# A graph layer and a selective-scan layer on eight cores: the core's own block scanned mid-way, gate products and input terms moved to GpSimd

**Profile.** The page is one execution under the profiler, slowest core; times in us unless marked ns, Lnnn a source line. Parts: engine busy times, 40 slices in busy tenths (PEclk is TensorE's granted clock), DMA queues, the critical chain, the costliest instruction groups (busy, mean ns, idle before and its releaser), DMA issues.

```text
span 371.6 us, 5398 instructions; the slowest of 8 cores (359.5 to 371.6 us)
## 1 busy us (share of the span) xinstructions
PE 304.1 (82%) x1504; PEld 260.3 (70%) x1504; DVE 236.0 (64%) x499; ACT 185.3 (50%) x343; POOL 93.3 (25%) x150
## 2 busy tenths in 40 slices
PE   0298997889998999798898959088429998999995
PEld 0287876668986878587776837075218887899995
DVE  1689789503464555959596883798598844366552
ACT  0575311120162757666775858186772721967350
POOL 1566676650101010101010000000058004952000
PEclk9999999989999999999999996777557888888887
DMA  7999999403000303030301103003000000000000
GB/s 180 286 326 337 345 338 345 161 2 113 0 2 1 116 3 116 1 118 0 117 3 54 63 0 118 0 2 116 4 2 0 1 0 2 1 2 0 2 3 33
DMA packets 6913, 30.77 MB, mean 83 GB/s; under 512 B 856, under 2 KB 1632, under 8 KB 4704
## 3 DMA queue, kind: packets, MB, share of 16 engines
q1 hardware_dynamic: 6448, 29.90, 24.2%
q10 hardware_dynamic: 432, 0.49, 0.7%
HBM read 29.86 MB, written 0.52 MB: 82 GB/s over the span
## 4 chain that ended last, share of the span: by engine, by line
PE 40%; DVE 20%; issue 12%; DMA 9%; SPq 8%; ACT 7%; POOL 2%; DVEq 1%; ACTq 0%; POOLq 0%
PE ps L64 14%; DMA arena<-adj_t 9%; PE ps L640 8%; PE ps L774 7%; DVE ps L1322 5%; SPq L445 5%; PE ps L751 3%; PE ps L731 3%; DVE arena L1308 3%; SPq L444 3%; PE ps L854 2%; DVE arena L1332 2%; ACT ps L1072 1%; DVE shared L1349 1%; DVE shared L1256 1%
## 5 line engine op out<-in xcount | busy, mean ns | idle before, releaser
L640 PE MATMUL ps<-zw,arena 128*128 128x256 f32 x512 | 120.0, 388 | 0.0
L640 PEld LDWEIGHTS ps<-zw,arena 128*128 128x128 f32 x512 | 97.2, 193 | 15.0 <-issue 2.3
L1322 DVE SCALAR_TENSOR_TENSOR ps<-shared,vec,ps 128x256 f32<-128x256 f32 x96 | 38.4, 481 | 19.0 <-ACT ps L1072 18.8
L1256 DVE TENSOR_REDUCE shared<-arena 128x256 f32<-128x2048 f32 x8 | 29.7, 3709 | 5.7 <-DMA arena<-adj_t 5.7
L64 PE MATMUL ps<-shared_parts,arena_parts 128*128 128x256 f32 x192 | 26.9, 305 | 0.5 <-DVE shared_parts L1540 0.5
L64 PE MATMUL ps<-arena_parts,shared_parts 128*128 128x256 f32 x192 | 26.9, 305 | 0.0
L731 PE MATMUL ps<-shared,win 128*128 128x256 f32 x112 | 26.7, 394 | 0.0
L64 PEld LDWEIGHTS ps<-shared_parts,arena_parts 128*128 128x128 f32 x192 | 26.2, 220 | 0.6 <-issue 0.6
L64 PEld LDWEIGHTS ps<-arena_parts,shared_parts 128*128 128x128 f32 x192 | 26.2, 220 | 0.4 <-issue 0.4
L774 PE MATMUL ps<-ones,ident 128*128 128x256 f32 x88 | 25.3, 459 | 0.0
L533 POOL TENSOR_SCALAR shared<-shared,vec 128x12 f32<-128x12 f32 x6 | 1.9, 318 | 92.4 <-DVE ps L1322 92.4
(11 more groups left out here) (181 smaller groups left out, 524.7 us busy)
## 6 DMA issues: line engine op xcount, KB each, us to landing
arena<-adj_t SPq DMA_DIRECT2D x16, 1024.0 KB, 32.1
arena<-w SPq DMA_DIRECT2D x16, 512.0 KB, 4.0
xrow<-x SPq DMA_DIRECT2D x4, 512.0 KB, 10.7
win<-w_in SPq DMA_DIRECT2D x1, 1024.0 KB, 31.2
wout<-w_out SPq DMA_DIRECT2D x1, 512.0 KB, 28.1
shared<-gnn_wt ACTq DMA_DIRECT2D x1, 256.0 KB, 7.0
wx<-w_x SPq DMA_DIRECT2D x1, 256.0 KB, 28.8
shared<-w_dt SPq DMA_DIRECT2D x1, 256.0 KB, 27.0
```

Of the source, the lines that this page charges most:

```text
L640: ins = pe.matmul(ps[:, GNN_BANK[k], i * D:(i + 1) * D], arena[t // TB][:, j, (t % TB) * P:(t % TB + 1) * P], zw[:, j, :], start=start, st ...
L1256: dve.tensor_reduce(colsum[:, i % 2, 0, :], arena[b][:, HEAD:NT, :].rearrange("p j l -> p l j"), AX, ALU.add).then_inc(cols_summed, 1)
L1322: ins = dve.scalar_tensor_tensor(u, stage[:, i, j:j + BL], vcol(V_CW + TAPS * i + j), u, ALU.mult, ALU.add)
```

**Starting point.**

| what | us |
| --- | --- |
| time, median of 3 runs (range) | 368.49 (368.29 to 373.23) |
| span of the profiled execution, slowest core | 371.6 |
| spans of the cores | 359.5 to 371.6 |
| TensorE / VectorE / ScalarE / GpSimd busy | 304.1 / 236.0 / 185.3 / 93.3 |
| window 150 to 200: TensorE, VectorE, ScalarE, GpSimd busy | 42.95, 39.56, 33.18, 3.73 |
| window 150 to 200, granted TensorE clock | 1.00 |
| window 260 to 280: TensorE, VectorE busy; clock | 8.12, 15.03; 0.50 |
| in-projection of a block (L731 x16), clock 1.0 / in the tail | 3.62 / 5.72 |
| x-projection (L751 x8) / delta projection (L767 x4) | 1.97 / 1.12 |
| convolution of a block (L1322 x12, in two halves) | 4.80 |
| softplus (L1030, L1034, L1038) | 1.03 + 1.06 + 1.06 |
| delta (L1308 x4) / du (L1332) / input term (L1339) / scan (L1349 x4) | 1.5 / 1.22 / 1.23 / 2.68 |
| ScalarE table load, one | 1.28 |
| GpSimd product of 128x512 values (L587) | 1.26 |
| first and last of the waits for the late rows (DVE L1493 to L1506) | 293.90 to 298.23 |
| first expert matmul (L64) | 313.50 |

**Task.**

```python
x = x + relu((d[:, None] * a * d[None, :]) @ layernorm(x) @ W.T + b)   # a = adj + I, d = rowsum(a) ** -0.5
inputs = layernorm(x)
xr = rmsnorm(inputs, w_rms1) @ W_in                # [2048, 1024]
xs, res = xr[..., :512], xr[..., 512:]
xs = silu(causal_conv(xs, 4 taps) + conv_b)
x_dbl = xs @ W_x                                   # dt (32), B (16), C (16)
delta = softplus(dt @ W_dt + b_dt)
dA_cs = exp(sum of delta * A over the rows AFTER l)   # a suffix sum
h = cumsum(delta * xs * B * dA_cs) / (dA_cs + 1e-12)
y = (sum over 16 states of h * C + xs * Dp) * silu(res)
x1 = y @ W_out + inputs
g = softmax(z @ W_gate)        # z = rmsnorm(x1, w_rms2), 8 experts, all of them computed
out = x + x1 + sum_e g[e] * (silu(z @ W1[e] + b1[e]) @ W2[e] + b2[e])
```

**Modification.** The order of the blocks becomes 0, 1, 2, 3, 7 (own), 4, 5, 6. The own block is scanned from zero in the middle. What the blocks before it leave behind is applied at the end: the last row of block 6's state, times the decay so far, is added to it. GpSimd takes both products of the input term, in quarters (one of 128x256 per channel group), the products with the gate and the work on the late rows, and the whole inverse root with its refinement step. The values of the graph rows stay in PSUM instead of being copied to SBUF, the convolution has two staging buffers, and ScalarE calls a throwaway activation ahead of some functions. Expert weights are loaded later than before. Lines of the diff that are left out are marked.

```diff
+SEQ = [0, 1, 2, 3, OWN, 4, 5, LAST]
...
+HOME = [2, 3, 4, 5, 6, OWN, 0, 1]
...
-                sync.wait_ge(gnn_done, TILES_BEFORE[b + 2])
...
+            def load_expert(e):
+                sync.dma_start(w1_of(e).rearrange("p (a n) -> p a n", a=CD), w1[e])\
+                    .then_inc(experts_loaded[e], 16)
+                sync.dma_start(w2_of(e), w2[e]).then_inc(experts_loaded[e], 16)
+            for p, b in enumerate(SEQ):
+                sync.wait_ge(xdbl_kept, p + 1)
                 sync.dma_start(bc_rows[:, b * BL:(b + 1) * BL], xdbl[DTR:XD, :]).then_inc(bc_saved, 16)
+                if p >= 5:
+                    sync.wait_ge(scanned, CI * (POS[HOME[p - 5] + 1] + 1))
+                    load_expert(p - 5)
...
+            sync.wait_ge(scanned, CI * NB)
+            load_expert(3)
+            sync.wait_ge(yg_made, TB * CI)
+            load_expert(4)
+            sync.wait_ge(mamba_half, TB)
+            for e in range(5, NE):
+                load_expert(e)
...
             def root_of_unit(k):
-                n = 2 * len(UNITS[k])
-                pool.wait_ge(var_made, k + 1)
-                pool.tensor_tensor(qr[:, 0:n], q[:, 0:n], mhalf[:, 0:n], ALU.pow).then_inc(rooted, 1)
+                a, n = 2 * TILES_BEFORE[k], 2 * len(UNITS[k])
+                pool.wait_ge(var_made, 2 * (k + 1))
+                me.did(pool.tensor_tensor(qr[:, a:a + n], q[:, a:a + n], mhalf[:, 0:n], ALU.pow))
+                sharpen(qr[:, a:a + n], q[:, a:a + n], qt[:, 0:n]).then_inc(rooted, 1)
...
+            def times_b(b):
+                pool.wait_ge(b0_kept, POS[b] + 1)
+                for m in range(CI):
+                    pool.wait_ge(u_made, CI * POS[b] + m + 1)
+                    timed[b, m] = me.did(pool.tensor_tensor(input_term(b)[:, m, :], u_of(b)[:, m, :],
+                                                            b0_rows[POS[b] % 2], ALU.mult))
+            def times_delta(b):
+                for m in range(CI):
+                    pool.wait_ge(delta_made, CI * POS[b] + m + 1)
+                    me.wait(timed[b, m])
+                    pool.tensor_tensor(input_term(b)[:, m, :], input_term(b)[:, m, :], delta(b)[:, m, :], ALU.mult)\
+                        .then_inc(bu0_made, 1)
...
+            def gate_decay():
+                for m in range(CI):
+                    pool.wait_ge(decays_done, m + 1)
+                    me.wait(gated[m])
+                    pool.tensor_tensor(decay_so_far[:, m, :], decay_so_far[:, m, :], gc[:, m, :], ALU.mult)\
+                        .then_inc(pg_made, 1)
...
+            def last_times_b():
+                pool.wait_ge(b0_kept, NB)
+                for m in range(CI):
+                    pool.wait_ge(u_made, CI * POS[LAST] + m + 1)
+                    pool.tensor_tensor(input_term(LAST)[:, m, :], u_of(LAST)[:, m, :], b0_rows[POS[LAST] % 2],
+                                       ALU.mult).then_inc(ub_made, 1)
...
+            gnn(96, 104)
+            turn(5)
+            gnn(104, 111)
+            halo_proj(T_, preT_last)
+            gnn(111, 112)
             in_proj(OWN)
-            x_proj(OWN - 1)
+            x_proj(3)
+            gnn(112, 117)
+            dt_proj(3)
+            gnn(117, 118)
+            first_b(3)
+            gnn(118, 131)
+            x_proj(OWN)
+            gnn(131, 137)
+            dt_proj(OWN)
+            first_b(OWN)
+            gnn(137, 139)
+            turn(6)
+            gnn(139, 141)
             gate_proj()
-            dt_proj(OWN - 1)
...
+            gnn(171, 176)
+            turn_worst()
+            x_proj(5)
+            dt_proj(5)
+            first_b(5)
+            turn(8)
+            in_proj(LAST)
+            keep_clock(4)
+            keep_clock(4)
+            x_proj(LAST)
+            dt_proj(LAST)
+            first_b(LAST)
+            gated_skip()
             keep_clock(20)
-            parts = [(gs, t) for t in range(TB)] + [(a_own, t) for t in range(TB)]
-            for i, (part, t) in enumerate(parts):
-                if part is a_own:
-                    if t == TB - 1:
-                        keep_clock(12)
...
+            def decays_so_far():
...
+                for m in range(CI):
+                    act.activation(decay_so_far[:, m, :], rsum[:, m, :], ACT.Exp, scale=a_pos[:, m:m + 1],
+                                   bias=decay_bias[:, m:m + 1]).then_inc(decays_done, 1)
...
+                    at.append(me.did(dve.scalar_tensor_tensor(rows_of(k, i), rows_of(k, i), deg[:, t:t + 1], gb[:, :],
+                                                              ALU.mult, ALU.add)))
...
+                    at[i] = me.did(dve.scalar_tensor_tensor(z_of(k, i), rows_of(k, i), 0.0, xrow[:, t, :],
+                                                            ALU.max, ALU.add))
...
+            def scan(b):
+                p = POS[b]
+                if b == LAST:
+                    dve.wait_ge(last_made, 1)
+                for m in range(CI):
+                    if b != LAST:
+                        dve.wait_ge(bu0_made, CI * p + m + 1)
+                    dve.wait_ge(a0_made, CI * p + m + 1)
+                    if b in (0, OWN):
+                        carried = 0.0
+                    else:
+                        carried = state(b - 1)[:, m, BL - 1:BL]
+                        dve.wait_ge(scanned, CI * POS[b - 1] + m + 1)
+                    dve.tensor_tensor_scan(state(b)[:, m, :], state(b)[:, m, :], input_term(b)[:, m, :],
+                                           carried, ALU.mult, ALU.add).then_inc(scanned, 1)
 
...
+            def outputs(general):
+                at = []
+                for m in range(CI):
+                    dve.wait_ge(pg_made, m + 1)
+                    dve.wait_ge(hg_made, m + 1)
+                    dve.wait_ge(scanned, CI * POS[LAST] + m + 1)
+                    at.append(me.did(dve.scalar_tensor_tensor(
+                        state(OWN)[:, m, :], decay_so_far[:, m, :], state(LAST)[:, m, BL - 1:BL], state(OWN)[:, m, :],
+                        ALU.mult, ALU.add)))
+                for m in range(CI):
+                    dve.wait_ge(th0_made, m + 1)
+                    me.wait(at[m])
+                    ins = dve.scalar_tensor_tensor(state(OWN)[:, m, :], th0[:, m, :], 1.0, state(OWN)[:, m, :],
+                                                   ALU.add, ALU.mult)
...
+            scan(3)
+            sums_after()
+            conv(4, 0)
+            conv(4, 2)
+            graph_rows(7)
+            split_dt(4)
+            norms(7)
+            scan(OWN)
+            scan_late()
+            conv(5, 0)
+            conv(5, 2)
+            graph_rows(8)
+            make_delta(4)
+            split_dt(5)
+            norms(8)
+            gate_u()
+            make_delta(5)
+            conv(LAST, 0)
+            conv(LAST, 2)
+            scan(4)
+            split_dt(LAST)
+            scan(5)
+            make_flag()
+            make_delta(LAST)
+            after_own()
+            dve.wait_ge(flag_made, 1)
+            any_left = dve.value_load(flag[0:1, 0:1])
+            last_input()
+            scan(LAST)
             at_branch = me.n
             with dve.If(any_left == 0):
-                late_rows_and_experts(False)
+                outputs(False)
...
```

More of the change, by code:

```diff
@@ L1 @@
+import itertools
 import math
@@ L23 @@
 OWN = NB - 1
+LAST = OWN - 1
+SEQ = [0, 1, 2, 3, OWN, 4, 5, LAST]
+POS = {b: p for p, b in enumerate(SEQ)}
+HOME = [2, 3, 4, 5, 6, OWN, 0, 1]
 CD = D // P
@@ L544, in _ @@
[L544 to L552, removed]
@@ L572, in _, with late_decays @@
-            me.wait()
-            pool.tensor_tensor(tl1, tl1, late1(gate), ALU.mult).then_inc(tc_made, 1)
-            pool.tensor_tensor(tl, tl, late(gate), ALU.mult).then_inc(tc_made, 1)
+            late_arg = []
+            def late_decays():
+                pool.wait_ge(delta_made, CI * (POS[OWN] + 1))
+                pool.tensor_tensor(al1, a_late1, late1(delta(OWN)), ALU.mult).then_inc(al_made, 1)
+                pool.tensor_tensor(al, a_late, late(delta(OWN)), ALU.mult).then_inc(al_made, 1)
+                late_arg.append(me.did(pool.tensor_tensor(du_late, late1(u_of(OWN)), late1(delta(OWN)), ALU.mult)))
@@ new lines, in late_terms, with late_args @@
+            def late_terms():
+                pool.wait_ge(late_kept, 1)
+                me.wait(late_arg[0])
+                pool.tensor_tensor(bul1, du_late, of_late1(0), ALU.mult).then_inc(bul_made, 1)
+                pool.tensor_tensor(bul, du_late[:, :, LATE1 - LATE:LATE1].unsqueeze(1).broadcast_to([P, NL, CI, LATE]),
+                                   of_late(0), ALU.mult).then_inc(bul_made, 1)
+            def late_args():
+                pool.wait_ge(r_made, 1)
+                me.did(pool.tensor_tensor(tl1, a_late1, late1(rsum), ALU.mult))
+                late_arg.append(me.did(pool.tensor_tensor(tl, a_late, late(rsum), ALU.mult)))
```

(256 more changed lines are left out.)

864 lines of the change are left out of this document (417 added, 447 removed).

**Effect.** The kernel now needs 9.0% less time.

The kernel after takes 338.27 us (median of 4 runs, 335.54 to 352.19; 337.75 without the last of these) against 369.78 us of the kernel before in the same sessions. The ratio is 0.910, with a 95% interval of 0.9005 to 0.9194: 31 us, 9%. Runs in which one die shows a lower clock than the other are left out of every ratio, and where two single times are given for a kernel, they are those of its other runs.

A forecast was written before the change was run, and what follows sets the result against it. The prediction took a chain to hold the loop, not TensorE, and the tail as the second deciding stretch. 368.5 - 29 (tail) - 11 (earlier graph end) = 328, plus 7 for sharing and queues: 335 us, 8 in 10 between 320 and 354.

The forecast's parts named there:

- the loop was held by a chain and not by TensorE: Old loop: 20.5 us a block, held by a chain through ScalarE copies, convolution, graph rows, delta, table load and silu.
- the forecast period of 17.5 to 18.5 us: New loop: time from block to block, forecast at 17.5 to 18.5 us where the old loop took 20.5.
- 15.3 us of work a block: Old loop: TensorE's work per block, graph matmuls included, put at about 15.3 us by the table's durations.
- the tail would shrink to 48 us: Last graph matmul to end of output projection: 77 us before, estimated 48 us after, a gain of about 29 us.
- The steps that apply the carry and make the output: Tail: carry and output steps left behind the last graph matmul, forecast at 3.4 us.
- The end of the graph work: End of the loop's graph matmuls: forecast near 215 us, 11 us earlier, although the loop gets one more block.
- the 17.8 us that the sum implies: New loop: the period behind a graph end near 215, counted as six periods from 103 plus 5 us.
- The 7 us that the forecast added: Whole kernel: 7 us added to 328 for GpSimd's sharing with VectorE and in-order queues that wait at new places.
- The price of sharing between GpSimd and VectorE: Beside a GpSimd product: input term 3.20 instead of 1.23 us, four scans 4.68 instead of 2.68.
- The story in which each block loses 6 us: Loop: sharing in every block, period about 27 us, graph end near 270, time about 382; slower by over 2%: 0.05.
- 2.5 us a block off VectorE's load in the loop: Loop: VectorE loses du and the input term, 2.5 us a block, one reason given for the shorter period.

**Why the prediction was right, and where a step missed.**

The time was forecast at 335 us, within 320 to 354; it came at 338.3.

**The main cause.** The own block stood last in the kernel before. With it left out that kernel took 338.7 instead of 369.2 us. Of these 30.6 us, 28 lay in the tail, the time from the last graph matmul to the last matmul of the output projection, and none in the loop ahead of it. Scanned in the middle, and with its gate and late-row work on GpSimd, it costs 14.5 us: with it left out the kernel after took 323.75 instead of 338.27 us. So it became about 16 us cheaper, of 31 us in all. TensorE does its 11 us of work on the block in the loop now, where it would otherwise wait 5.8 us and waits 0.7.

The second cause is that GpSimd makes the input terms. With them back on VectorE the kernel after took 353.4 and 354.2 us, 15 to 16 us more. The parts are not independent. The change without this offload brings 15 us (369.2 to 353.95 us, with two small parts undone as well), the offload alone in the kernel before brings nothing (ratio 1.000, 0.988 to 1.012), and on top of the rest it brings 16.

**That the loop was held by a chain and not by TensorE** was right only in part. TensorE waited 14.2 us in the old loop and 0.7 us in the new one, and the forecast period of 17.5 to 18.5 us came at 18.2. But the forecast gave TensorE 15.3 us of work a block. In the old loop it was busy 42.95 of 50 us and waited 2.35 us of each 20.5, so it had 18.1 us of work a block. The chain held only those 2.35 us, and the new loop runs at TensorE's pace, 123.30 busy of 124 us. So the step that failed here is TensorE's work per block, and that the period came as forecast was partly luck.

**That the tail would shrink to 48 us** was right in size: it went from 76.7 to 48.5 us. The kernel before without its own block has a tail of 48.6 us as well. The steps that apply the carry and make the output took 4.6 us, where 3.4 were forecast. What the forecast did not have is that this tail needs the offload: with the input terms on VectorE it is 59 us.

**The end of the graph work was mis-sized.** It was to come 11 us earlier and came 2.7 us earlier. I had let the new loop start where the old one did; the first in-projection comes 5.4 us later. About 2.2 us of that is ten more graph matmuls placed ahead of it (18 that take 4.05 us, instead of 8 that take 1.89, between the second transposition and the in-projection). For the rest no run was made; TensorE waits 1.7 us there for the first normed tile, on the slowest core as on the others looked at, where it did not wait in the kernel before; the root and its refinement are now on GpSimd. Of the other 3 us, six periods of 18.2 instead of the 17.8 us that the sum implies give 2.4. The 7 us that the forecast added for GpSimd's sharing with VectorE and for in-order queues covered this error, and not what they were named for: that the time came within 3 us of the forecast is in part luck.

**The price of sharing between GpSimd and VectorE was set too high.** The 32 scans took 24.2 us in all against 23.4 before (28 at 20.7 and the own block's 2.68). Some sets of four are stretched, from 2.68 to as much as 4.16 us, but TensorE's waits in the whole loop are 0.7 us. The story in which each block loses 6 us, the period becomes 27 us and the time 382 us didn't come near; the input terms, which it also had stretched, are no longer made by VectorE.

**What the offload does was misjudged.** The forecast booked the input terms on GpSimd as 2.5 us a block off VectorE's load in the loop, and before the input terms were put back I expected that to cost at most 6 us, since VectorE was only 66% busy there. It cost 15 to 16, and by the marks 7 of them fall in the loop and 10 in the tail. In the tail TensorE's waits are 21.5 us with the terms on VectorE and 11.8 without. There VectorE works in a fixed order, and the whole-block products stand ahead of steps that TensorE waits for: the split of the rows for delta and the flag on which the kernel's branch depends. VectorE's share of busy time, 79% of the tail in the kernel before and after alike, said nothing about it.

**What stays open.** How the 15 us of the change without the offload divide between the own block's place, the late rows and gate products on GpSimd, and the roots there, was not separated; the runs without the own block take all of its parts away together. Which of these parts the offload needs is open too. In the kernel before, the offload stretched VectorE's refinement of the root from 0.16 to 0.58 us a step, and the change moves that refinement to GpSimd, so the new order need not be the reason. Times of single kernels are uncertain by 1 or 2 us, and the ratio of the kernel after without its own block by 1.6%, some 6 us.

**What to carry to other kernels.**

Look for serial work that stands at the end and needs little of what comes before it. If a linear recurrence can be started from zero and corrected by one product later, its block can be worked off where the busiest engine has waits, and only the correction stays behind. Then look again at what bounds the tail. Here an offload that measured as nothing in the old kernel was worth as much as all the rest of the change in the new one, so try the parts together as well as alone. Judge an offload by what stands behind the moved work in the engine's queue, and not by the engine's share of busy time alone.

**What the hardware showed that was not expected.**

How much GpSimd slows VectorE depends on the instruction. From the timeline of the kernel after (core 3), a convolution that reads and writes PSUM and then a scan with all operands in SBUF, each beside GpSimd's products:

```profile
198.00 4.80 DVE L1651 SCALAR_TENSOR_TENSOR ps<-shared,vec,ps 128x256 f32<-128x256 f32 x12
...
198.93 2.78 POOL L596 TENSOR_TENSOR arena<-arena,shared 128x256 f32<-128x256 f32 x4
...
211.21 4.16 DVE L1672 TENSOR_TENSOR_SCAN arena<-arena 128x256 f32<-128x256 f32 x4
211.72 4.16 POOL L647 TENSOR_TENSOR xrow<-arena,shared 128x256 f32<-128x256 f32 x4
```

The convolution took its 4.80 us as without company, and the four products 2.78 us. The scan took 4.16 us instead of 2.68 and the products beside it 4.16 instead of 2.78, so both engines pay. Small operations pay most: in the kernel before with its input terms on GpSimd, three VectorE operations on 128x4 values took 0.58 us each instead of 0.16. They started 0.68 and 0.69 us apart, the pace of GpSimd's products (2.78 / 4 = 0.695).

The Trainium skill, page "SBUF — State Buffer", section "SBUF: two separate sides", says that the two engines share one pair of ports as an exclusive lock, which on VectorE's side an instruction with two SBUF inputs takes against a GpSimd instruction that reads SBUF; the trace agrees on which instructions pay, with 4.80 us unchanged where one input is in PSUM and 4.16 for 2.68 where both are in SBUF. By the same section the other engine then blocks fully. The small operations look like that, but the scan and its products were both done in 4.67 us (211.21 to 215.88), where one behind the other would take 2.68 + 2.78 = 5.46.

A product of 128x256 took GpSimd about 0.70 us alone (2.78 for four), and VectorE 0.31 (1.22 for the whole block of four): 2.3 times as long. The Trainium skill, page "GPSIMD Engine Reference", section "4.1 Engine selection", advises VectorE for such products, as GpSimd is about twice as slow; the factor is near the 2.3 of the trace, and the advice did not hold here, where TensorE waited for VectorE's queue: the products on the slower engine made the kernel 15 to 16 us faster.
